# Quantised feed-forward: scaling and residual addition in one VectorE operation from PSUM

### What does this kernel compute?

```python
def _weight_quant(w):
    scale = 1.0 / jnp.clip(jnp.mean(jnp.abs(w)), 1e-05)
    return jnp.clip(jnp.round(w * scale), -1.0, 1.0) / scale
def _act_quant(x):
    scale = 127.0 / jnp.clip(jnp.max(jnp.abs(x), axis=-1, keepdims=True), 1e-05)
    return jnp.clip(jnp.round(x * scale), -128.0, 127.0) / scale
def _bitlinear(x, w):
    return jnp.einsum('bsi,oi->bso', _act_quant(x), _weight_quant(w))
...
    gate = jax.nn.silu(_bitlinear(x, w_gate))      # w_gate, w_up: 1024 x 256
    up = _bitlinear(x, w_up)
    return _bitlinear(gate * up, w_down)           # w_down: 256 x 1024
...
x = x + jnp.tanh(g_ffn[1]) * _L1_ffn_ref(_layernorm(x, axis=-1), ...)
```

### What does the change do?

ScalarE's scaled copy into zd and GpSimd's addition go, and with them the tile zd and the semaphore z_zd. VectorE does both as one scalar_tensor_tensor that reads d_bank, multiplies by zrd and adds x_all. It stands at step i for tile i-3, ahead of VectorE's product zh of tile i+1. TensorE's last product and GpSimd's zrd now wait for z_res, the signal of that operation. The loop has one step more.

```diff
--- before.py
+++ after.py
@@ -268,7 +268,6 @@
         z_stats, z_eps, z_rstd, z_xn, z_max, z_dq, z_xq = (counted(n) for n in (
             "z_stats", "z_eps", "z_rstd", "z_xn", "z_max", "z_dq", "z_xq"))
         z_dq0, z_deq, z_h2, z_rd, z_nm, z_xm = (counted(n) for n in ("z_dq0", "z_deq", "z_h2", "z_rd", "z_nm", "z_xm"))
-        z_zd = counted("z_zd")
         z_xT, z_xTs, z_g, z_u, z_silu, z_h, z_hmax, z_hdq = (counted(n) for n in (
             "z_xT", "z_xTs", "z_g", "z_u", "z_silu", "z_h", "z_hmax", "z_hdq"))
         z_hq, z_hT, z_hTs, z_d, z_res = (counted(n) for n in ("z_hq", "z_hT", "z_hTs", "z_d", "z_res"))
@@ -1328,7 +1327,6 @@
         zxn = sb("zxn", [P, 4, D], F32, p4)
         zxT = sb("zxT", [P, 2, KD, P], BF16, p4)
         zg, zh = sb("zg", [P, 2, 512], F32, p4), sb("zh", [P, 2, FF], F32, p4)
-        zd = sb("zd", [P, 2, D], F32, p4)
         zhT = sb("zhT", [P, 2, KF, P], BF16, p4)
         QMAX = 127.0
         stored = [sem("stored0"), sem("stored1")]
@@ -1339,7 +1337,7 @@
         turned = (WgT, WuT, WdT)
 
         def loop4(step):
-            for i in range(-5, NT + 3):
+            for i in range(-5, NT + 4):
                 step(i)
 
         def tile(n):
@@ -1382,14 +1380,9 @@
                     n = i
                     if tile(n):
                         pool.wait_ge(z_hmax, nth(n + 1))
-                        pool.wait_ge(z_zd, nth(n - 3))
+                        pool.wait_ge(z_res, nth(n - 3))
                         pool.sem_inc(pool_goes, 1)
                         pool.tensor_scalar(zrd[:, n % 4:n % 4 + 1], col(zhdq, n), dmean[:, 0:1], 1.0, ALU.mult, ALU.mult).then_inc(z_rd, 1)
-                    n = i - 3
-                    if tile(n):
-                        pool.wait_ge(z_zd, nth(n + 1))
-                        pool.sem_inc(pool_goes, 1)
-                        pool.tensor_tensor(x_all[:, n, :], x_all[:, n, :], zd[:, n % 2, :], ALU.add).then_inc(z_res, 1)
                 pool.memset(rnd[:, :], ROUND).then_inc(t_rnd, 1)
                 loop4(step)
 
@@ -1421,12 +1414,6 @@
                     if tile(n):
                         act.wait_ge(z_hdq, nth(n + 1))
                         act.activation(zh[:, n % 2, :], zh[:, n % 2, :], ACT.Identity, scale=col(zhsc, n), bias=rnd[:, 0:1]).then_inc(z_hq, 1)
-                    n = i - 2
-                    if tile(n):
-                        act.wait_ge(z_rd, nth(n + 1))
-                        act.wait_ge(z_d, nth(n + 1))
-                        act.wait_ge(z_res, nth(n - 1))
-                        act.activation(zd[:, n % 2, :], d_bank[:, 0:D], ACT.Identity, scale=zrd[:, n % 4:n % 4 + 1]).then_inc(z_zd, 1)
                 act.activation(warm[:, :], gates[:, 0:1], ACT.Silu)
                 act.wait_ge(t_rnd, 1)
                 for w in range(3):
@@ -1457,6 +1444,12 @@
                         dve.wait_ge(z_dq0, nth(n + 1))
                         dve.wait_ge(z_xq, nth(n - 1))
                         dve.reciprocal(col(zsc, n), col(zdq, n)).then_inc(z_dq, 1)
+                    n = i - 3
+                    if tile(n):
+                        dve.wait_ge(z_rd, nth(n + 1))
+                        dve.wait_ge(z_d, nth(n + 1))
+                        dve.scalar_tensor_tensor(out=x_all[:, n, :], in0=d_bank[:, 0:D], scalar=zrd[:, n % 4:n % 4 + 1],
+                                                 in1=x_all[:, n, :], op0=ALU.mult, op1=ALU.add).then_inc(z_res, 1)
                     n = i + 1
                     if tile(n):
                         dve.wait_ge(z_hT, nth(n - 1))
@@ -1513,7 +1506,7 @@
                     n = i - 2
                     if tile(n):
                         pe.wait_ge(z_hTs, nth(n + 1))
-                        pe.wait_ge(z_zd, nth(n))
+                        pe.wait_ge(z_res, nth(n))
                         for j in range(KF):
                             m = pe.matmul(d_bank[:, 0:D], zhT[:, n % 2, j, :], WdT[:, j, :], start=(j == 0), stop=(j == KF - 1))
                         m.then_inc(z_d, 1)
```

### Where does the old version spend its time?

How to read it: one execution, slowest core, us unless ns; L and a number is a source line. 1 busy time by engine, 2 the same in 40 slices (tenths; PEclk the granted TensorE clock), 3 DMA queues, 4 the chain that set the end, 5 groups by cost and what they waited for, 6 DMA issues and landing times. The chain is left out here.

```text
span 917.0 us, 22921 instructions
## 1 busy us (share of the span) xinstructions
PE 853.2 (93%) x6834; PEld 714.1 (78%) x6850; DVE 610.9 (67%) x2214; ACT 648.3 (71%) x1801; POOL 487.2 (53%) x989
## 2 busy tenths in 40 slices
PE   4899999999999999999999989996999995898996
PEld 3799988888888889898898856664889883566664
DVE  2566666666666666666667666644777765999994
ACT  3677777777777778787778667652444444899996
POOL 2655455545545553555365533462555525788883
PEclk9999999999999999999999999998999998999999
DMA  7410110011011101110030200000222210001101
GB/s 201 128 47 2 47 46 22 24 46 46 2 44 46 46 0 46 46 46 0 23 115 2 93 2 0 1 1 1 70 70 69 69 46 1 13 24 36 36 24 58
DMA packets 31412, 37.46 MB, mean 41 GB/s; under 512 B 6017, under 2 KB 22529, under 8 KB 31361
## 3 DMA queue, kind: packets, MB, share of 16 engines
q1 hardware_dynamic: 31072, 36.85, 12.5%
q10 hardware_dynamic: 288, 0.00, 0.0%
HBM read 24.26 MB, written 12.58 MB: 40 GB/s over the span
## 5 line engine op out<-in xcount | busy, mean ns | idle before, releaser
L433 POOL TENSOR_SCALAR probs<-probs,rowinv 128x128 f32<-128x128 f32 x256 | 97.3, 380 | 159.7 <-DVE rowinv L685 158.3
L545 ACT ACTIVATE probs<-probs,negmax 128x256 f32<-128x256 f32 x256 | 127.7, 499 | 0.0
L434 POOL TENSOR_SCALAR probs<-probs,rowinv 128x256 f32<-128x256 f32 x256 | 124.2, 485 | 0.0
L907 PE MATMUL banks<-ident,probs 128*128 128x128 f32 x768 | 107.7, 276 | 2.0 <-POOL probs L434 2.0
L679 DVE CUSTOM_DVE_ANT_0 probs<-banks,mask 128x256 f32<-128x256 f32 x256 | 107.4, 419 | 0.0
L894 PE MATMUL banks<-k_sb,q_sb 64*128 64x256 f32 (+1 forms) x1024 | 102.4, 340 | 2.2 <-ACT q_sb L536 1.5
L685 DVE RECIPROCAL rowinv<-rowsum 128x4 f32<-128x4 f32 x128 | 22.5, 176 | 122.2 <-ACT probs L545 122.1
L543 ACT ACTIVATE probs<-probs,negmax 128x128 f32<-128x128 f32 x256 | 100.6, 393 | 2.1 <-DVE negmax L679 2.1
L894 PEld LDWEIGHTS banks<-k_sb,q_sb 64*128 64x128 f32 x1024 | 86.3, 189 | 17.1 <-issue 11.6
L921 PE MATMUL banks<-probsT,v_sb 128*64 128x256 f32 (+1 forms) x1024 | 97.3, 332 | 0.0
L907 PEld LDWEIGHTS banks<-ident,probs 128*128 128x128 f32 x768 | 86.8, 142 | 5.4 <-POOL probs L434 3.0
(11 more groups left out here) (238 smaller groups left out, 2392.7 us busy)
## 6 DMA issues: line engine op xcount, KB each, us to landing
x_all<-in_x_dram SPq DMA_DIRECT2D x16, 256.0 KB, 2.8
ctx_sb<-in_ctx_dram SPq DMA_DIRECT2D x16, 256.0 KB, 3.0
ctx_turned_high<-cTH SPq DMA_DIRECT2D x16, 256.0 KB, 2.4
ctx_turned_low<-cTL SPq DMA_DIRECT2D x16, 256.0 KB, 2.6
acH<-ctx_turned_high SPq DMA_DIRECT2D x16, 256.0 KB, 2.7
acL<-ctx_turned_low SPq DMA_DIRECT2D x16, 256.0 KB, 2.9
out_dram<-x_all SPq DMA_DIRECT2D x16, 256.0 KB, 2.1
raw<-in_L_xattn_W_q_dram SPq DMA_DIRECT2D x1, 1024.0 KB, 8.1
```

Source lines behind the costliest of these rows:

```text
L433: pool.tensor_scalar(probs[:, r, 0:P], probs[:, r, 0:P], rowinv[:, r, 0:1], 1.0, ALU.mult, ALU.mult)
L434: pool.tensor_scalar(probs[:, r, P:BLK], probs[:, r, P:BLK], rowinv[:, r, 1:2], 1.0, ALU.mult, ALU.mult).then_inc(norm_done, 1)
L545: act.activation(probs[:, r, P:BLK], probs[:, r, P:BLK], ACT.Exp, bias=negmax[:, r, 1:2], scale=-1.0, accum_out=rowsum[:, r, 1:2]).then_in ...
L907: i = pe.transpose(pT_bank[h][:, n * P:(n + 1) * P], probs[:, r, c:c + P], ident[:, :])
```

### What were the times without the change?

| | |
|---|---|
| Measured, median of 3 | 918.38 us |
| The profiled execution's own time | 919.04 us |
| Its span in the profile | 917.0 us |
| Busy, TensorE / VectorE / ScalarE / GpSimd | 93% / 67% / 71% / 53% |
| The last stage | about 777 us to the end |

### What was expected?

The prediction took VectorE to bound the last stage: 12.2 us for 24 steps, about 0.6 us for step 27, 0.9 us for TensorE's later entry and -0.8 us at the end, together +12.9 on 918.4: 931.3 us, range 927 to 935.

### Faster or slower?

The edit cost 0.98% of the run time.

The changed kernel takes 927.41 us (median of 4; 925.25 to 927.60) against 917.91 us for the kernel before in the same comparison (median of 4): 9.5 us slower. The ratio of the means is 1.0098, 95% interval 1.0081 to 1.0116, which is 9.0 us; against the median of ten later runs of the kernel before (918.45 us) it is 9.0 us too. The profiled executions have spans of 925.8 us and 917.0 us, 8.8 us apart; what follows accounts for these 8.8 us.

The account below looks back on a forecast made before the run.

Parts of the forecast that it names:

- a full step goes from 4.29 to about 4.80 us: Last stage: VectorE's added operation, 0.51 us with its pause, lengthens each full step; over steps 3 to 26, 12.2 us.
- The row of the third stage: A third-stage operation of the same kind and shape, from PSUM, scaled, added to x: 478 ns, used to cost the new one.
- The 4.29 us: Last stage: time from one large VectorE product to the next (851.10 to 855.39 us), taken as leaving VectorE no room.
- The relief of the other two buys nothing: Last stage: taking 475 ns per tile off ScalarE and 729 ns off GpSimd gains nothing in a full step.
- Step 27: Last stage, the step after VectorE's statistics end: said still to lack room, costing about 0.6 us.
- The later entry of TensorE into the end: TensorE's last product waits for the addition ahead of VectorE's large product, so it enters the end an estimated 0.9 us later.
- The shorter path behind the last product: At the end, GpSimd's 0.73 us and a hand-over drop out behind the last product: -0.8 us.
- The rival: Without GpSimd's addition VectorE's operations shorten some 0.5 us a tile; pace stays 4.29 us, time 917.6 us; given little chance.

### Why was the prediction right in direction and off in size?

The forecast was 931.3 us (927 to 935), slower with a chance of 0.96. It came out slower, at 927.41 us, near the low end: +9.5 us where +12.9 was forecast.

**The main cause of the slowdown was named rightly.** VectorE was already full in the last stage and got one operation more. With that operation added and nothing taken off the others, a tile took 4.55 us; with GpSimd's addition cut to a quarter in the kernel before, it took 4.16 us, VectorE's own need; in the changed kernel it takes 4.52 us. 24 tiles x 0.365 us = 8.8 us of VectorE's time.

**The step that failed: "a full step goes from 4.29 to about 4.80 us", 24 x 0.51 = 12.2 us.** By the starts of VectorE's large products these 24 steps grew by 9.1 us, and without the clock and the pauses named below by 7.1 us. Two errors in the step make up the missing 5.1 us:

- The operation was charged 0.478 us plus a pause of 0.03 us. In these traces that pause stands where an operation needs the result of the one ahead (the large product of 1.28 us and the maximum over it start 1.31 us apart). The new operation needs neither neighbour's result: the next one starts 0.40 us after it and it starts 0.08 us before its predecessor's end, so it costs a tile 0.36 to 0.37 us, 24 x 0.14 = 3.4 us less than charged. The row of the third stage gave its duration rightly (478 ns; 483 ns measured), but a duration isn't a cost in the queue.
- The 4.29 us was taken for VectorE's own pace, since its idle 1.23 us in 20 looked like pauses between operations. Some of it was a wait for GpSimd, about 0.1 us a tile. VectorE alone needs 4.16 us, which the first 13 tiles showed; the two products that were read (at 851.10 and 855.39 us) lay behind the turn, where GpSimd had run out of slack and set the pace. So VectorE had 0.12 us a tile free over tiles 14 to 27, and 1.7 us of the new work went into that. With three quarters of each addition left out, the kernel before did these tiles in 1.7 us less, and 2.5 us less in all.

"The relief of the other two buys nothing" held nearly: with the old work of ScalarE and GpSimd kept beside the new operation a tile took 4.55 us, at most 0.03 us more, and GpSimd didn't hold VectorE up.

**What was not forecast:** 1.3 us in one step, where TensorE first waited 2.38 us for its bank and then ran at a lower clock (granted 0.91 over 780 to 800 us, 1.00 in the kernel before), and 0.7 us of short pauses of VectorE, whose cause is open. By luck these 2.0 us made up for part of the overestimate of 5.1 us.

**Smaller terms.** Step 27, for which 0.6 us was charged, cost nothing (4.17 us against 4.27). The later entry of TensorE into the end, put at 0.9 us, fits tiles 27 to 31 in size (+1.0 us), but that its wait for the bank is the reason isn't shown: with the fused operation 1.3 us earlier in the step these tiles took 15.41 us, against 15.59 in the changed kernel and 14.63 before. The shorter path behind the last product was put at -0.8 us and showed -0.9 us. The earlier place left the pace at 4.55 us and gave 926.34 us, so the place of the operation isn't the cause of the slowdown.

**The rival**, that GpSimd's addition stretches VectorE's operations by 0.5 us a tile, had nothing in it. VectorE's maximum to zamax lasted 0.39 us in tiles where the addition ran beside it for its whole length, and 0.42 us behind a wait even before the first addition. The longer rows of it in the kernel before (0.42 us, from tile 14 on) are those that waited for GpSimd. The maximum to zhmax lasted 1220 ns in both kernels.

### What carries over to other kernels?

Cost an added operation by the distance from one start to the next in the timeline, once for operations that depend on their predecessor and once for those that don't. The sum of durations overstated the second kind here (0.48 us in the group, 0.37 us in the queue). Before you name the engine that sets the pace, read the pace early and late in the stage: a slower engine with slack takes over only once its slack is used up, here some ten tiles after its additions began. An operation that lasts longer beside another engine's work may only have started behind a wait: compare rows of both kinds before calling it contention. Fusing two operations of two engines into one of a third pays only if the third has room; here it freed 1.2 us a tile on two engines and lengthened the tile by 0.24 to 0.37 us.

### What did the runs show of the hardware that wasn't expected?

- Two VectorE operations without a dependency overlapped in the records by 0.08 us; a drain between them turned 0.40 us from start to start into 0.68 us, of which 0.20 us was idle.
- VectorE's maximum over 128x256 lasted 0.42 us when it started behind a wait and 0.39 us when it started on the heels of the operation ahead, whether GpSimd's addition ran beside it or not.
- TensorE's granted clock fell behind a wait of 2.4 us in the changed kernel and in the one with the drain (0.83 over 790 to 800 us), between its two levels in the mean, but not in the kernel with the old work kept, which waited as long (2.41 us). Of the four runs of the changed kernel one took 925.25 us at a mean clock of 0.989 and three 927.36 to 927.60 us at 0.986; only one of the three has a trace. What decides it stays open.
- VectorE's pauses of about 0.3 us came in the same tiles in several kernels: tile 14 took 4.87 us in the changed kernel, 4.81 with the operation at the head, 4.90 with the old work kept and 5.07 with the drain. The rows put them down to no other engine's wait (0.27 us "issue" ahead of the fused operation); their cause wasn't tried. That VectorE sets the pace isn't enough for them: the kernel before with its addition narrowed did tile 14 in 4.16 us.
